# Attention scores of two heads in the two 64-row halves of TensorE's array, with the row maxima placed by DMA

## The chip, the cores and the metric

One Trainium2 chip, eight cores (two dies of four). Each core takes two of the sixteen batches and runs the same program; nothing is exchanged between them. The metric is the device time in microseconds of the slowest core. A comparison is made from several executions of each kernel.

## The reference, cut to what matters

Four layers in a row on x (16 x 256 x 128) with a context of 1601 rows. Five attentions with 16 heads of 8 dimensions take nearly all the time: self, cross (layer L0), causal self, cross (L1) and a masked cross (L2). Each is, with its own weights and norms around it,

```python
Q = (q_in @ wq + bq).reshape(B, Sq, H, dk).transpose(0, 2, 1, 3)
K = (kv_in @ wk + bk).reshape(B, Skv, H, dk).transpose(0, 2, 1, 3)
V = (kv_in @ wv + bv).reshape(B, Skv, H, dk).transpose(0, 2, 1, 3)
scores = jnp.einsum('bhqd,bhkd->bhqk', Q, K) / math.sqrt(dk)
probs = jax.nn.softmax(scores, axis=-1)
attn = jnp.einsum('bhqk,bhkd->bhqd', probs, V)
return attn.transpose(0, 2, 1, 3).reshape(B, Sq, D) @ wo + bo
```

The last layer (L3) is a linear attention without a softmax. Feed-forwards follow the second and the fourth attention.

## The kernel before

A **job** `Job(p, b)` is one attention p = 0..4 (self, cross, causal self, cross, masked cross) of one batch b = 0, 1. A job has 16 heads, taken as 8 pairs and 4 quads. A score is the product of queries and keys that are each cut into bf16 parts, so that six products of parts (`K_PART`, `Q_PART`) stand for one of full precision: 6 x 8 = 48 rows of contraction for each head (`HEAD_ROWS`). The tile `kx` holds, for a pair of heads, 48 rows of head a = 0, then 48 of head a = 1, three rows of ones (`MAX_ROW`, 96) and three rows for the mask (`MASK_ROW`, 99); the rest is filled. `qx` holds each head by itself over all these rows, the other head's 48 rows being zero, with minus the row maximum of each query, cut into three bf16 parts, in rows 96 to 98. So a score matmul gives the score less its maximum, and ScalarE only has to take the exponential.

For every quad of heads there are two passes over the keys:

- **Maxima** (tasks `mx`, `mxt`, line 1073): for each head, 128 queries and 512 keys one matmul of 96 x 128 by 512 columns into one of three banks `work` (the ring, `Ring`), and one VectorE reduction of that bank to a maximum (line 1344). A cross quad has 24 of them, and 8 short ones of 65 keys (`mxt`). `nm` (lines 1356 to 1371) makes and cuts the negated maxima; `mt` (line 1103) turns them with 8 small matmuls into partitions 96 to 98 of two work banks, and two ScalarE copies (line 1209) put them into rows 96 to 98 of `qx`. A task `mx` takes two fills of the ring, one for each head, and waits for each bank just ahead of its own matmul.
- **Scores and values**: a step `st` (line 1004) is two matmuls of 512 columns, which fill two banks (`score`), and one exponential of 1024 columns by ScalarE (line 1189). A step waits for the exponential of the step before the last. `pv` (line 1025) multiplies the exponentials of two steps with the values, eight matmuls of 256 columns in float32 in four column groups. A cross quad has 13 steps and 7 `pv` (the last of each is short); `qc` (line 1203) copies the sums.

All of it runs in the order of one list, `PLAN`, that `make_plan` writes before the program is built: it picks the next task by estimated durations (`stages`), urgencies and due times. Each engine walks that list in order and does its share, so a wait on any engine holds up all that stands behind it there. SyncE (SP) issues most DMAs; the keys of cross jobs are cut by GpSimd, stored to DRAM and spread into `kx` through GpSimd's queue (`kstore`, `kspread`, lines 829 and 1537). A task `clear` fills the rest of `kx` and the mask rows of `qx` by DMA from a tile in `hid` (lines 925 and 928). A masked job clears rows 96 to 98 of `qx` with a memset on VectorE (line 1383) ahead of its maxima.

The wait for the placed maxima stands at the first step of every quad:

```python
if (j, pair, s) == score_steps(j, pair // 2)[0]:
    pe.wait_ge(max_placed.sem, max_placed.at((j, pair // 2, 1)))
```

## Time and profile before

| | us |
|---|---|
| Median of 3 runs | 798.23 (796.94 to 799.23) |
| Profiled execution, span of the slowest core | 797.5 (others from 789.4) |
| TensorE busy | 674.8 (85%) |
| VectorE busy | 562.6 (71%) |
| ScalarE busy | 457.2 (57%) |
| GpSimd busy | 132.2 (17%) |
| Chain that ended last, TensorE's share | 44% (VectorE 13%) |
| VectorE L1344, 576 reductions | 367.0 |
| TensorE L1073, 896 matmuls of maxima | 233.0 |
| TensorE L1004, 688 matmuls of scores | 203.6 |
| TensorE L1025, 2752 records of values | 188.8 |

The profile gives no time of its own for the profiled execution beyond its span, which lies 0.7 us under the median and inside the three runs. Busy times of one engine count overlaps once. A matmul's record is longer than the time that it keeps the next one waiting, since matmuls are pipelined: the distance of starts tells the cost. L numbers are lines of the kernel. Times in a timeline or a window are microseconds from the start of the span.

### The profile page before, as it was taken

How to read it: one execution, taken by the hardware profiler on the slowest of the kernel's cores; microseconds unless marked ns; L12 is line 12 of the kernel's file. 1: busy time of each engine (PE TensorE's matmuls, PEld its weight loads, DVE VectorE, ACT ScalarE, POOL GpSimd, SP SyncE). 2: the span in 40 equal slices, each digit the busy share in tenths (PEclk: the TensorE clock that was granted, in tenths of full speed). 3: DMA queues.
4: the chain of work that ended last, by engine and by line, in shares of the span. 5: the costliest groups of instructions: out<-in, count | busy, mean ns of one | idle time of the engine just before them, and what ended most of it. 6: DMA issues, size and time to landing. Idle time of an engine off the chain costs nothing.

```text
span 797.5 us, 13987 instructions; the slowest of 8 cores (789.4 to 797.5 us)
## 1 busy us (share of the span) xinstructions
PE 674.8 (85%) x5356; PEld 299.3 (38%) x5356; DVE 562.6 (71%) x1138; ACT 457.2 (57%) x599; POOL 132.2 (17%) x182
## 2 busy tenths in 40 slices
PE   4575657999999999927799989999999899998982
PEld 2333322333354354323354433543335334332321
DVE  4532849888878977216876888868887887889804
ACT  3253420687776666811276747766776576765780
POOL 4423420032013300000000350107000220000000
PEclk8877866899999999976599999999999999999995
DMA  6899760503071600080220150643109120000000
GB/s 154 194 160 194 159 123 0 192 5 124 2 120 46 199 5 2 20 145 0 60 62 1 53 154 1 105 128 101 44 17 154 42 41 1 1 2 7 2 1 7
DMA packets 36103, 56.40 MB, mean 71 GB/s; under 512 B 2248, under 2 KB 29482, under 8 KB 35908
## 3 DMA queue, kind: packets, MB, share of 16 engines
q0 software_dynamic: 5280, 29.69, 18.3%
q1 hardware_dynamic: 30470, 24.89, 12.4%
q10 hardware_dynamic: 288, 0.95, 0.4%
q8 instruction: 42, 0.69, 0.4%
q14 instruction: 23, 0.19, 0.1%
HBM read 33.02 MB, written 20.54 MB: 67 GB/s over the span
## 4 chain that ended last, share of the span: by engine, by line
PE 44%; DVE 13%; ACT 4%; issue 3%; DMA 3%; POOL 0%; DVEq 0%; POOLq 0%; SPq 0%; ACTq 0%
PE out_bank L1025 13%; PE score L1004 12%; PE work L1073 11%; DVE part_max L1344 6%; DMA qx<-q_parts 2%; ACT probs L1189 2%; ACT qx L1209 2%; PE work L1090 1%; PE score L1008 1%; PE work L1137 1%; PE work L1144 1%; PE work L1055 1%; PE work L1103 1%; PE work L1131 1%; PE work L1110 1%
## 5 line engine op out<-in xcount | busy, mean ns | idle before, releaser
L1344 DVE TENSOR_REDUCE part_max<-work 128x1 f32<-128x512 f32 x576 | 367.0, 684 | 91.1 <-PE work L1073 88.2
L1189 ACT ACTIVATE probs<-score 128x1024 f32<-128x1024 f32 (+1 forms) x344 | 338.5, 1022 | 137.7 <-PE score L1004 120.3
L1073 PE MATMUL work<-kx,qx 96*128 96x512 bf16 (+4 forms) x896 | 233.0, 347 | 49.7 <-DMA qx<-q_parts 17.9
L1004 PE MATMUL score<-qx,kx 128*128 128x512 bf16 (+1 forms) x688 | 203.6, 394 | 5.6 <-ACT qx L1209 3.6
L1025 PE MATMUL out_bank<-probs,vx 128*9 128x256 f32 (+1 forms) x2752 | 188.8, 386 | 1.3 <-ACT probs L1189 1.1
L1073 PEld LDWEIGHTS work<-kx,qx 96*128 96x128 bf16 (+1 forms) x896 | 71.4, 101 | 183.0 <-issue 71.1
L1025 PEld LDWEIGHTS out_bank<-probs,vx 128*9 128x9 f32 (+1 forms) x2752 | 60.4, 90 | 101.3 <-issue 59.4
L1004 PEld LDWEIGHTS score<-qx,kx 128*128 128x128 bf16 (+1 forms) x688 | 64.4, 102 | 81.7 <-issue 14.7
L1209 ACT CAST qx<-work 3x512 bf16<-3x512 f32 x80 | 46.3, 578 | 51.1 <-PE work L1103 45.6
L1347 DVE TENSOR_REDUCE neg_max<-work 128x2 f32<-128x512 f32 x64 | 41.1, 686 | 39.2 <-PE work L1073 32.0
L1568 POOL TENSOR_SCALAR var_eps<-mean_var 128x2 f32<-128x2 f32 x16 | 3.6, 223 | 389.9 <-DVE mean_var L1435 389.9
L1103 PE MATMUL work<-ident_bf,max_part 128*3 128x128 bf16 x320 | 29.2, 237 | 14.5 <-DVE max_part L1371 12.2
L1103 PEld LDWEIGHTS work<-ident_bf,max_part 128*3 128x3 bf16 x320 | 20.4, 90 | 32.6 <-issue 20.8
L858 POOL TENSOR_TENSOR k_full<-k_full,k_part 128x400 f32<-128x400 f32 (+1 forms) x24 | 22.7, 945 | 59.1 <-ACT k_part L1257 59.0
L1537 POOL DMA_DIRECT2D kx<-k_parts x12 | 7.8, 656 | 130.0 <-PE score L1004 112.5
L1406 DVE RECIPROCAL recip<-work 128x16 f32<-128x16 f32 x20 | 5.1, 254 | 30.9 <-PE work L1110 30.4
L1203 ACT COPY quad_out<-out_bank 128x256 f32<-128x256 f32 x32 | 11.9, 373 | 22.1 <-PE out_bank L1025 20.1
L860 POOL TENSOR_TENSOR k_part<-k_full,k_part 128x400 bf16<-128x400 f32 (+1 forms) x24 | 22.0, 917 | 0.7
L1338 DVE TENSOR_REDUCE part_max<-work 128x4 f32<-128x260 f32 x48 | 18.3, 423 | 4.0 <-PE work L1073 2.1
L1266 ACT COPY x_t<-work 128x256 f32<-128x256 f32 x8 | 3.0, 374 | 30.7 <-PE work L1131 30.5
L1050 PE MATMUL work<-ctx_n,w_next 128*128 128x400 f32 (+1 forms) x16 | 11.1, 815 | 8.2 <-DMA ctx_n<-in_ctxT_dram 8.2
L1266 ACT COPY yt<-work 128x256 f32<-128x256 f32 x6 | 2.3, 376 | 26.3 <-PE work L1131 26.3
(135 smaller groups left out, 515.1 us busy)
## 6 DMA issues: line engine op xcount, KB each, us to landing
kx<-k_parts POOLq DMA_DIRECT2D x12, 1200.8 KB, 16.1
k_parts<-k_part POOLq DMA_DIRECT2D x6, 1200.8 KB, 7.5
k_parts<-k_part POOLq DMA_DIRECT2D x6, 800.5 KB, 6.6
ctx_n<-in_ctxT_dram SPq DMA_DIRECT2D x5, 800.5 KB, 8.4
qx<-q_parts SPq DMA_DIRECT2D x20, 192.0 KB, 4.0
k_parts<-k_part POOLq DMA_DIRECT2D x6, 400.2 KB, 5.9
q_parts<-q_part SPq DMA_DIRECT2D x10, 192.0 KB, 3.0
w_rest<-in_w_rest_dram SPq DMA_DIRECT2D x2, 930.0 KB, 8.5
```

Source lines behind the costliest of these rows:

```text
L858: ops.tensor_tensor(f, f, part[:, 0, :], ALU.subtract).then_inc(split.sem, 1)
L860: ops.tensor_tensor(part[:, 2, :], f, part[:, 1, :], ALU.subtract).then_inc(split.sem, 1)
L1004: last = nc.tensor.matmul(score[n % 2][0:m, x, :, :], kx[k, j.b][:, pr, 128 * tl:128 * tl + m], qx[j.b][:, 2 * pr:2 * pr + 2, :], start=Tr ...
L1025: last = nc.tensor.matmul(out_bank[HEAD_SUMS * h4:HEAD_SUMS * h4 + VW, :], vx[k, j.b][0:m, tl, 4 * quad + h4, :], probs[0:m, slot, pair if ...
L1073: return nc.tensor.matmul(o_, qx[j.b][0:rows, h, 128 * i:128 * i + 128], kx[k, j.b][0:rows, h // 2, at:at + n], start=True, stop=j.p != CA ...
L1103: last = nc.tensor.matmul(banks[x][MAX_ROW:MAX_ROW + 3, at:at + 128], max_part[:, slot, i, 2 * x + a, :], ident_bf[:], start=True, stop=Tr ...
L1189: nc.scalar.activation(probs[0:m, n % PROB_SLOTS, :, :, :], score[n % 2][0:m], ACT.Exp).then_inc(probs_ready.sem, 1)
L1203: nc.scalar.copy(sums[:, quad, :], out_bank[:]).then_inc(quad_copied.sem, 1)
L1209: nc.scalar.copy(qx[j.b][MAX_ROW:MAX_ROW + 3, h:h + 2, :], work[ring.bank(fill)][MAX_ROW:MAX_ROW + 3, :].rearrange("p (h n) -> p h n", h=2 ...
L1338: nc.vector.tensor_reduce(part_max[:, slot, a::2, :, MCHUNKS], s[:, 0:2 * QT * MTAIL].rearrange("q (p i n) -> q p i n", p=2, i=QT), AX_X, ...
L1344: nc.vector.tensor_reduce(part_max[:, slot, h4, i, c:c + 1], s[:], AX_X, ALU.max).then_inc(free, 1)
L1347: nc.vector.tensor_reduce(neg_max[:, slot, :, h4:h4 + 1], s[:].rearrange("q (i n) -> q i n", i=QT), AX_X, ALU.max, negate=True).then_inc(f ...
```

## The change

The two heads of a pair go into the two halves of the array. Head a = 0 has rows 0 to 63 and head a = 1 rows 64 to 127: 48 rows of parts, three rows for the mask (`MASK_ROW` = 48) and three for the maxima (`MAX_ROW` = 51). `qx` holds a pair, not a head, so it has half the size. A matmul of maxima takes one half with 51 rows (54 in the masked job); the two heads' matmuls stand behind each other and write to different banks. A step of scores is four matmuls of 256 columns, two in each half. The pair of work banks is now waited for ahead of both matmuls. `mt` is two matmuls into one bank and one copy of 12 partitions; a new task `mp` then places the three rows of each head with a DMA of its own, four for a quad, on SP. The filled rows are written by VectorE (`set_rows`), all 128 partitions of `kx` and `qx`, the constant of each row being taken from sums over the identity; the DMAs from `hid` and the memset of masked jobs are gone. The planner's durations change, and with them the order.

```diff
-MAX_ROW = 2 * HEAD_ROWS
-MASK_ROW = MAX_ROW + 3
+HALF = 64
+MASK_ROW = HEAD_ROWS
+MAX_ROW = MASK_ROW + 3
+ALL_ROWS = MAX_ROW + 3
...
     if name == "mx":
-        return [("pe", 0.86 if j.p == CAUSAL else 0.43), ("dve", 1.2)]
+        return [("pe", 0.7 if j.p == CAUSAL else 0.26), ("dve", 1.28)]
...
+    if name == "mp":
+        return [("sp", 4 * DMA_ISSUE), ("dma", DMA_LATENCY)]
...
+                elif name == "mp":
+                    quad = task[2]
+                    slot = max_slot((j, quad))
+                    wait_apart(sp, max_turned.sem, max_turned.at((j, quad)))
+                    for h4 in range(4):
+                        at = HALF * (h4 % 2) + MAX_ROW
+                        sp.dma_start(qx[j.b][at:at + 3, 2 * quad + h4 // 2, :], max_rows[3 * h4:3 * h4 + 3, slot, :])\
+                            .then_inc(max_placed[slot].sem, 16)
...
                     if (j, pair, s) == score_steps(j, pair // 2)[0]:
 
-                        pe.wait_ge(max_placed.sem, max_placed.at((j, pair // 2, 1)))
+                        placed = max_placed[max_slot((j, pair // 2))]
+                        pe.wait_ge(placed.sem, placed.at((j, pair // 2)))
...
                         m = tile_rows(tl) if k == CROSS else 128
-                        last = nc.tensor.matmul(score[n % 2][0:m, x, :, :], kx[k, j.b][:, pr, 128 * tl:128 * tl + m],
-                                                qx[j.b][:, 2 * pr:2 * pr + 2, :], start=True, stop=j.p != CAUSAL)
...
+                        for a in range(2):
+                            half = slice(HALF * a, HALF * a + ALL_ROWS)
+                            last = nc.tensor.matmul(score[n % 2][0:m, a, x, :], kx[k, j.b][half, pr, 128 * tl:128 * tl + m], qx[j.b][half, pr, :],
+                                                    start=j.p != CAUSAL, stop=j.p != CAUSAL or x == 1, tile_position=(HALF * a, 0))
...
+                    def max_scores(o_, pair, a, i, at, n, stop=True):
+                        half = slice(HALF * a, HALF * a + rows)
+                        return nc.tensor.matmul(o_, qx[j.b][half, pair, 128 * i:128 * i + 128], kx[k, j.b][half, pair, at:at + n],
+                                                start=j.p != CAUSAL, stop=stop, tile_position=(HALF * a, 0))
 
                     for a in range(2):
                         ring.wait_free(pe, fills[a])
...
+                    elif k == CROSS:
+                        last = [max_scores(banks[a][:], pair, a, i, MCHUNK * c, MCHUNK) for a in range(2)]
...
-                    for x in range(2):
-                        ring.wait_free(pe, fills[x])
-                        for a in range(2):
-                            for i in range(QT):
-                                at = (a * QT + i) * 128
-                                last = nc.tensor.matmul(banks[x][MAX_ROW:MAX_ROW + 3, at:at + 128], max_part[:, slot, i, 2 * x + a, :], ident_bf[:],
-                                                        start=True, stop=True, tile_position=(0, MAX_ROW))
-                        last.then_inc(full[x], 1)
+                    for i in range(QT):
+                        last = nc.tensor.matmul(banks[0][0:12, 128 * i:128 * i + 128], max_part[:, slot, i, :, :].rearrange("p h c -> p (h c)"),
+                                                ident_bf[:], start=True, stop=True)
+                    last.then_inc(full[0], 1)
...
+                    nc.scalar.copy(max_rows[:, slot, :], bank[0:12, 0:SQ]).then_inc(max_turned.sem, 1)
...
+            def set_rows(tile, which):
+
+                words = tile.bitcast(F32)
+                return nc.vector.tensor_copy(words, two_ones[:, which:which + 1].to_broadcast([128, words.shape[1]]))
...
+                if name == "clear":
+                    set_rows(kx_flat[k, b][:], 0).then_inc(keys_set[k][b], 1)
```

The order moves with it. On TensorE, in the last job (masked cross, second batch), these are the matmuls from the turning of the third quad's maxima to that quad's first steps. Before:

```order
L1103 MATMUL work<-ident_bf,max_part 3x128 x8
L1025 MATMUL out_bank<-probs,vx 9x256 x4
L1073 MATMUL work<-kx,qx 128x512 x2
L1004 MATMUL score<-qx,kx 128x512 x2
L1073 MATMUL work<-kx,qx 128x512 x2
```

and now:

```order
L1111 MATMUL work<-ident_bf,max_part 12x128 x2
L1039 MATMUL out_bank<-probs,vx 9x256 x4
L1083 MATMUL work<-kx,qx 128x512 x10
L1021 MATMUL score<-qx,kx 128x256 x8
L1083 MATMUL work<-kx,qx 128x512 x2
L1021 MATMUL score<-qx,kx 128x256 x4
L1039 MATMUL out_bank<-probs,vx 9x256 x8
```

Between the turned maxima and the first score that needs them stood one pair of maxima (two matmuls of 512 columns), and now stand five pairs.

On SP, where the first cross job begins (its first batch), before:

```order
L956 DMA qx<-q_parts 48x8x256 x2
L896 DMA w_rest<-in_w_rest_dram 128x1860 x2
L871 DMA rows<-in_rows_dram 128x2304
L902 DMA ctx_n<-in_ctxT_dram 128x1601
L829 DMA q_parts<-q_part 128x3x256
```

and now:

```order
L959 DMA qx<-q_parts 48x8x256 x2
L905 DMA w_rest<-in_w_rest_dram 128x1860 x2
L885 DMA rows<-in_rows_dram 128x2304
L967 DMA qx<-max_rows 3x256 x20
L911 DMA ctx_n<-in_ctxT_dram 128x1601
L967 DMA qx<-max_rows 3x256 x4
```

The four small DMAs of the first cross quad stand right behind the three large loads of the remaining weights.

## Rows read from the trace of the kernel before

**Rows 1.** The page's first line.
```profile
span 797.5 us, 13987 instructions; the slowest of 8 cores (789.4 to 797.5 us)
```
**Rows 2.** Windows: length, busy PE, PEld, DVE, ACT, POOL, clock, DMA share, GB/s.
```profile
164.40:225.10 60.70, 60.12 (x519) 22.79 (x518) 50.14 (x94) 45.80 (x56) 12.90 (x17) 1.00 0.14 44
225.10:313.50 88.40, 84.50 (x697) 42.16 (x698) 71.96 (x150) 61.34 (x83) 14.49 (x21) 0.98 0.36 83
...
359.80:426.80 67.00, 55.92 (x340) 27.08 (x339) 51.19 (x113) 25.81 (x37) 1.86 (x4) 0.76 0.13 36
426.80:505.80 79.00, 75.53 (x657) 30.96 (x656) 63.48 (x124) 53.49 (x69) 20.28 (x28) 0.98 0.18 54
505.80:597.30 91.50, 88.68 (x759) 38.41 (x760) 74.87 (x144) 64.17 (x82) 19.95 (x28) 1.00 0.35 83
597.30:696.40 99.10, 93.30 (x801) 43.47 (x802) 80.09 (x146) 65.75 (x82) 9.76 (x4) 0.98 0.28 50
696.40:762.50 66.10, 61.33 (x527) 23.57 (x528) 55.54 (x119) 43.57 (x51) 1.88 (x4) 0.97 0.01 3
...
0.00:116.90 116.90, 65.36 (x371) 33.97 (x371) 55.35 (x107) 40.94 (x68) 45.02 (x64) 0.77 0.82 168
```
**Rows 3.** Windows: one cross quad with nothing else beside it.
```profile
562.40:581.63 19.23, 18.91 (x175) 7.23 (x178) 16.64 (x32) 14.18 (x16) 0.00 (x0) 1.00 0.01 2
```
**Rows 4.** Timeline of that quad: start, us, engine, line, operation, count, idle before.
```profile
568.95 0.11 PEld L1073 LDWEIGHTS work<-kx,qx 96*128 96x128 bf16 x2 [0.43 <-issue]
...
569.38 2.59 DVE L1344 TENSOR_REDUCE part_max<-work 128x1 f32<-128x512 f32 x4 [0.23 <-PE work L1073]
569.40 1.03 PE L1004 MATMUL score<-qx,kx 128*128 128x512 bf16 x4
570.03 1.94 ACT L1189 ACTIVATE probs<-score 128x1024 f32<-128x1024 f32 x2 [0.88 <-PE score L1004]
...
570.26 0.60 PE L1073 MATMUL work<-kx,qx 96*128 96x512 bf16 x2
...
570.79 1.05 PE L1025 MATMUL out_bank<-probs,vx 128*9 128x256 f32 x16
...
571.78 0.42 PE L1073 MATMUL work<-kx,qx 96*128 96x65 bf16 x8
```
**Rows 5.** Groups by line and form: ScalarE's copies that place the maxima.
```profile
L1209 ACT CAST qx<-work 3x512 bf16<-3x512 f32 x80 | 46.3, 578 | 51.1 <-PE work L1103 45.6 <-ACT k_part L1257 0.4 <-ACT qx L1209 0.4
```
**Rows 6.** DMA issues: engine, count, KB each, median us to landing.
```profile
kx<-hid SPq DMA_DIRECT2D x2, 800.5 KB, 26.4
...
q_parts<-q_part SPq DMA_DIRECT2D x10, 128.0 KB, 2.1
...
rows<-in_rows_dram SPq DMA_DIRECT2D x1, 1152.0 KB, 11.7
```
**Rows 7.** Timeline: SP's issues of two DMAs.
```profile
111.74 1.25 SPq L956 DMA_DIRECT2D qx<-q_parts  x2
```
**Rows 8.** Chain in order of time: the longest piece of it.
```profile
340.27 18.75 DMA qx<-q_parts
```
**Rows 9.** Timeline: GpSimd and VectorE at the same time.
```profile
96.11 3.27 POOL L1555 TENSOR_TENSOR k_full<-k_full,k_part 2x1601 f32<-2x1601 f32 x1
96.45 3.08 DVE L1377 CAST q_part<-q_full 128x256 bf16<-128x256 f32 x1
```
**Rows 10.** Timeline: two memsets on VectorE, at the start and in a masked job.
```profile
3.47 1.76 DVE L1304 MEMSET qx<- 128x2048 f32 x1 [0.38 <-issue]
...
534.85 1.76 DVE L1383 MEMSET qx<- 3x2048 f32 x1 [0.48 <-issue]
```
**Rows 11.** Windows: TensorE's clock, columns as in rows 2.
```profile
138.00:140.00 2.00, 1.04 (x3) 0.41 (x3) 2.00 (x5) 0.15 (x1) 0.00 (x0) 0.50 0.00 0
...
144.00:146.00 2.00, 2.00 (x7) 0.64 (x6) 1.82 (x5) 0.87 (x2) 0.00 (x0) 0.60 0.43 125
...
762.50:777.40 14.90, 13.49 (x130) 3.78 (x130) 0.00 (x0) 12.97 (x15) 0.00 (x0) 1.00 0.00 1
```

176 lines of the change are left out of this document (84 added, 92 removed).

## The prediction

> **What bounds the kernel now.** The span is 797.5 us on the slowest core, and all eight lie within 8.1 us of each other [rows 1], so no die is disturbed and the slowest core stands for the rest. I read the windows next. In the six long stretches of cross attention, 484.8 us together, TensorE is busy for 93 to 99% of the time, VectorE for 80 to 84%, ScalarE for less, and the clock is full or nearly so [rows 2]. TensorE sets the pace there. In the one quad with nothing else beside it (19.23 us) TensorE is busy 18.91 us, VectorE 16.64, ScalarE 14.18 [rows 3]: VectorE is the second limit, and only 2.6 us below the first. That small distance is the main number of this prediction.
>
> The timeline of that quad shows how the matmuls add up [rows 4]. One round starts at 568.95 and the next work of its kind at 571.78: 2.83 us. Four score matmuls and the next pair of maxima start 0.86 apart (569.40 to 570.26), which is 0.215 a matmul of 512 columns; the values take 0.99 (570.79 to 571.78). VectorE's four reductions take 2.59, idle 0.23 before them.
>
> **What the halves save on TensorE.** A cross quad has 24 matmuls of maxima and 13 steps of two matmuls of 512 columns. Now each pair of maxima may run side by side, and a step is two pairs of 256 columns. No operation of the trace uses the two row halves, so I bound it: 0.215 for a pair or a step if the halves overlap fully, 0.43 if not at all. The nearest row is the values, in four column groups: 16 records of 256 columns in 0.99 us, where 16 in a row would take 1.72 at the 0.107 that 256 columns cost the scores. So groups of columns overlap, and I take 0.23 for groups of rows. So 12 x 0.23 + 13 x 0.23 for maxima and steps, 6.5 x 0.99 for the values and some 0.35 for the short tail and the turned maxima: 12.5 us a quad instead of 18.9. Each half needs its own weights: a step loads four times 128 columns where it loaded twice. The row on that is the tail of the maxima, eight matmuls of 65 columns with eight loads in 0.42 us, at most 0.053 each [rows 4], so four loads take 0.21 and hide behind the 0.215. The Trainium skill speaks against this step: TensorE: Matmul & The Clock Gate (LDWEIGHTS, loading the stationary operand) gives a load as its columns over 1.2 GHz, 107 ns for 128, so four would take 0.43 and the scores would gain nothing; by it the quad would need 15.1 us of TensorE, which still lies under VectorE's 16.64, and the sum below would not change. The measured load decides.
>
> **What VectorE then allows.** The reductions do not change. With TensorE at 12.5 us and ScalarE at 14.18 less about 0.8 (two copies of 0.578 become one [rows 5]), VectorE's 16.64 is the floor. It isn't reached, for two reasons in the program. Both banks must now be free ahead of a pair, so with three banks a pair can only start when the first reduction of the pair before has ended; a reduction starts 0.43 after the first matmul (568.95 to 569.38 [rows 4]), 0.5 with the signal, against about 0.61 that VectorE still has to work. And TensorE works its list in order. I stepped one quad of the new order through with 0.23, 0.99, 0.61 a reduction and 0.95 an exponential: three of the twelve pairs come late, each just behind a `pv` of 0.99, by 0.5, 0.55 and 0.36 us. 16.64 + 1.4 = about 18.1 us a quad instead of 19.23, VectorE at 92%.
>
> Over the six stretches VectorE is busy 50.14 + 71.96 + 63.48 + 74.87 + 80.09 + 55.54 = 396.1 us [rows 2]. Two memsets of 1.76 in the masked jobs go [rows 10]: 392.6. At 92% this needs 427 us, at the 86.5% of the lone quad before (16.64 of 19.23) 454. Projections, feed-forwards and value projections stand between the pairs in four of the six stretches and are all in the list's order, so I take 90%: 436, **49 us less** than 484.8 (between 31 and 58).
>
> **The placed maxima.** They used to be two copies by ScalarE. Now: one copy, four DMAs issued by SP, and their flight. In the order rows five pairs of maxima stand between the turning and the first score, where one stood. By my walk the first step is due 5.8 us after the turned maxima. The path costs about 1.05 on ScalarE (up to one exponential ahead of the copy, and the copy), 4 x 0.62 for the issues [rows 7], and 2.1, the shortest flight in the trace [rows 6]: 5.65. It just fits. What can go wrong are the flights: small DMAs that meet a spread of keys have taken up to 18.75 us [rows 8]. That one had many pieces and a small one needs only a few turns, so I charge 0.25 a cross quad, **6 us more** (0 to 48). Behind the waiting SP stand the stores of queries and loads of context; their due times in the list are long ahead. TensorE's wait for the maxima holds up everything behind it, the next maxima too, so VectorE runs dry after one pair.
>
> **At one place it can't fit.** The four DMAs of the first cross quad stand behind the three loads of the remaining weights on SP's queue (order rows), of which the last landed 11.7 us after its issue [rows 6]. Five or six pairs of maxima (1.22 each) cover some 7 of it: **4 us more** (0 to 8).
>
> **The front**, 0 to 117 us, waits mostly for DMA (share 0.82 [rows 2]). Two fills of 800 KB each, 26.4 us in flight [rows 6], go, and the spreads beside them get that time. Against that, VectorE writes two `kx` of 6404 words in a row: by the memset of 2048 words in 1.76 [rows 10] 5.5 us each, by twice that 11. They stand between the splits of the second batch's keys and ahead of the first maxima. The first job's scores now also wait for SP, which has the second job's key spread ahead of them. I net this at **3 us more** (8 less to 12 more). The pages of the skill have a rule here: SBUF — State Buffer (two separate sides) says that VectorE and GpSimd take a shared pair of ports in turn, each for a whole instruction, if VectorE copies float32 within SBUF. The trace has the collision: a cast that takes far less elsewhere took 3.08 us under a GpSimd operation of 3.27 [rows 9]. By that rule the two fills would hold GpSimd's key splits in the same stretch; it is rival 4.
>
> **The rest.** The stretch 359.8 to 426.8 has its clock at 0.76 and waits in a chain of short work [rows 2]; what the halves save there, the flights of the causal job's maxima take back: 0. The end (762.5 to 777.4) is steps and values alone, 14.9 us with ScalarE busy 12.97 [rows 11]: **2 us less**.
>
> **Sum:** -49 + 6 + 4 + 3 - 2 = -38; 797.5 - 38 = 759.5, and the median lies 0.7 above the profiled span: **760 us**.
>
> **Rivals.**
>
> 1. *The wait for placed maxima takes the place of the one removed* (ends slower). Place: the first step of every quad, with VectorE dry behind it. For it: 5.65 against 5.8 leaves nothing, and in the last job's second quad only three pairs stand between (its order has the same form). Against it: most of the run has an idle DMA (0.01 to 0.36 [rows 2]). Price: 24 cross quads times the lateness beyond what I charged. From 1.6 us a quad (38 / 24) the kernel is no faster. At 1 us: 784; at 2.25: 814. Chance 0.20, of which 0.06 beyond the turning point.
> 2. *The halves don't run side by side*, so the change doesn't do what it says. TensorE's matmuls are as long as before, each pair holds two banks for 0.43 instead of 0.215, and the flights, loads and front (13) stay: some 805 us. For it: no row shows row halves. Against it: the column groups overlap. The skill's same page (packing small matmuls) has four row tiles at 3.07 times the speed of one; by it the sum stands. Chance 0.07.
> 3. *The clock falls.* TensorE would have work for 12.5 of 18.1 us. With maxima alone, busy 1.04 of 2.00 us, the clock stood at 0.50, and it rose where TensorE was busy 2.00 of 2.00; with steps and values alone it stayed at 1.00 for 14.9 us [rows 11]. At half clock a quad would take 25 us of TensorE, but then TensorE is busy without a gap, which is what brought the clock back. It costs nothing until the mean is under 12.5 / 19.2 = 0.65; at 0.6 throughout, 24 x 1.6 = 38 and no gain, about 798. Chance 0.04, half of it gain, half within or beyond no change.
> 4. *The fills hold GpSimd*: two fills of 5.5 us delay the first cross keys by that: 11 more, 771. Chance 0.05.
>
> **How the numbers follow.** A measurement of this kernel tells 0.3% (2.4 us) from no change. The forecast case (VectorE paces, 735 to 778) has 0.64. Faster is 0.64 + 0.14 + 0.02 + 0.05 = 0.85; rival 1 beyond its point (0.06), rival 2 (0.07) and the other half of rival 3 (0.02) make 0.15, of which I give 0.03 to within 0.3% of no change: same 0.03, slower 0.12. The range starts at 730 (58 less by VectorE at 92%, 8 by the front, 2 at the end, no lateness: 730) and ends at 793, rival 1 short of its turning point. Outside stand rival 2, the far part of rival 1, half of rival 3 and some 0.03 below.
>
> **What would show it.** Right: in a lone cross quad VectorE over 90% busy with reductions ending most of TensorE's waits; four score matmuls starting within 0.25 us; first steps of quads not led by a wait on the maxima's DMAs of more than 0.3 us, but for the first cross quad, some 4 us; the clock at 0.9 or more in the six stretches. Wrong: score matmuls of a step 0.1 us apart throughout (rival 2), a quad's first score led by microseconds on `qx<-max_rows` (rival 1), a clock of 0.5 to 0.7 in lone quads (rival 3), GpSimd's first key splits 5 us or more apart (rival 4).

## The result, and the profile after

The change makes the kernel **slower: 879.14 us** (median of 4 runs, 878.02 to 880.40) against 798.73 before on the same chip, a ratio of 1.102 (95% interval 1.100 to 1.104). The forecast was 760, between 730 and 793, faster with a chance of 0.85. Its sign, its value and its range all missed. Now and then an execution of any of these kernels is slower, with the cores of one die at a lower clock; the medians count such runs and the ratios leave them out.

First the page's first line and the busy times of the kernel after, then its cores.

```profile
span 877.3 us, 15234 instructions; the slowest of 8 cores (852.0 to 877.3 us)
## 1 busy us (share of the span) xinstructions
PE 609.3 (69%) x5730; PEld 259.2 (30%) x5740; DVE 566.7 (65%) x1142; ACT 420.4 (48%) x559; POOL 139.1 (16%) x183
```
```profile
die 0 (median of its cores): 865.7 us, clock 0.790
die 1 (median of its cores): 872.1 us, clock 0.785
```

TensorE does less (609.3 us for 674.8), ScalarE does less, VectorE nearly the same, and no engine is busy for more than 69% of the span. The second view is the one that stands out: the mean granted clock is 0.79 on every core. The kernel before had 0.91 (0.906 on its slowest core, 0.912 on the median of either die). Both dies and all cores show it, so it belongs to the program.

The windows of the kernel after, between the same tasks as those of [rows 2], with the same columns:

```profile
0.00:132.60 132.60, 70.00 (x398) 33.62 (x398) 68.91 (x130) 36.96 (x64) 50.99 (x63) 0.63 0.67 134
180.60:242.40 61.80, 50.26 (x574) 18.90 (x574) 50.19 (x94) 41.32 (x49) 8.19 (x11) 0.89 0.14 43
242.40:347.80 105.40, 83.93 (x715) 33.39 (x720) 72.50 (x146) 55.83 (x78) 14.06 (x21) 0.79 0.33 70
392.60:460.60 68.00, 43.74 (x290) 20.76 (x292) 47.16 (x104) 18.45 (x29) 2.81 (x6) 0.65 0.13 27
460.60:547.40 86.80, 72.19 (x752) 26.14 (x754) 68.47 (x142) 53.58 (x70) 20.52 (x29) 0.90 0.18 60
547.40:655.70 108.30, 79.91 (x838) 35.17 (x838) 73.07 (x142) 60.25 (x78) 20.72 (x30) 0.84 0.32 71
655.70:775.30 119.60, 86.69 (x886) 43.12 (x885) 79.41 (x151) 61.71 (x78) 10.10 (x5) 0.83 0.24 43
775.30:842.90 67.60, 52.21 (x580) 20.07 (x580) 51.94 (x113) 41.14 (x48) 1.88 (x4) 0.82 0.01 4
842.90:857.70 14.80, 12.28 (x156) 4.13 (x156) 0.00 (x0) 12.76 (x15) 0.00 (x0) 0.88 0.01 3
```

The six stretches of cross attention (windows 2, 3 and 5 to 8) take 549.5 us instead of 484.8: 65 us more where 49 less were forecast. VectorE is busy for 395.6 of them, 72%, not 90%, at a clock of 0.79 to 0.90 where it was 0.97 to 1.00. The front gives another 16 (the first of these windows' tasks ends at 180.6 instead of 164.4). The stretch 392.6 to 460.6 and the end are what they were, within 1 us. 65 + 16 is the whole loss of 80, within 1 us.

How much of this is the clock? The trace's record of the clock cuts the six stretches at its changes. The first row sums the 22 windows at full clock, the second the 16 at 1.2 GHz; the windows behind them are a quad wholly at full clock and its neighbour:

```profile
sum 375.46, PE 303.96 PEld 130.47 DVE 290.98 ACT 250.35 POOL 50.25; mean PE 13.82 PEld 5.93 DVE 13.23 ACT 11.38 POOL 2.28
sum 174.09, PE 121.25 PEld 46.36 DVE 104.63 ACT 63.51 POOL 25.22; mean PE 7.58 PEld 2.90 DVE 6.54 ACT 3.97 POOL 1.58
```
```profile
639.40:655.70 16.30, 13.73 (x188) 5.69 (x188) 14.45 (x29) 13.13 (x16) 2.14 (x4) 1.00 0.05 7
620.20:639.40 19.20, 16.39 (x188) 6.27 (x188) 15.46 (x30) 12.98 (x15) 0.00 (x0) 0.82 0.01 2
```

VectorE is busy for 78% of the parts at full clock and 60% of those at half clock. At 78% the work of the half-clock parts would have taken 135 us instead of 174, so I estimate 39 us for the low clock, and rather less, as 19 us of the two long waits shown further down lie in the same parts. The forecast's 90% was missed at full clock too. This one quad comes near it (14.45 of 16.30 us, 89%); another, 775.3 to 793.0, has 82%, and the stretches as a whole stay at 78%.

The costliest groups of the kernel after (line, engine, names, count, busy and mean ns, idle before and who ended it):

```profile
L1364 DVE TENSOR_REDUCE part_max<-work 128x1 f32<-128x512 f32 x576 | 368.3, 685 | 112.1 <-PE work L1083 109.8 <-issue 0.2 <-DVE att L1423 0.2
L1197 ACT ACTIVATE probs<-score 128x1024 f32<-128x1024 f32 (+1 forms) x344 | 335.8, 1023 | 202.3 <-PE score L1021 193.9 <-ACT max_rows L1219 2.5 <-ACT k_part L1266 0.7
...
L1083 PE MATMUL work<-kx,qx 48*128 48x512 bf16 (+4 forms) x896 | 158.0, 384 | 129.2 <-DVE part_max L1364 89.5 <-DMA qx<-q_parts 18.8 <-DVE neg_max L1367 7.4
L1021 PE MATMUL score<-qx,kx 54*128 54x256 bf16 (+1 forms) x1376 | 141.8, 308 | 50.9 <-DMA qx<-max_rows 42.9 <-ACT probs L1197 6.9
```

TensorE waits 89.5 us for VectorE's reductions ahead of maxima while VectorE waits 109.8 us for those maxima: each waits for the other, which is a hand-over that is too tight and no engine's limit. And the scores wait 42.9 us for the placed maxima.

The halves themselves work. A timeline at full clock:

```profile
631.75 0.39 PE L1083 MATMUL work<-kx,qx 51*128 51x512 bf16 x2
631.76 0.54 PEld L1021 LDWEIGHTS score<-qx,kx 54*128 54x128 bf16 x8
...
631.98 0.60 PE L1021 MATMUL score<-qx,kx 54*128 54x256 bf16 x8
...
632.51 1.05 PE L1039 MATMUL out_bank<-probs,vx 128*9 128x256 f32 x16
```

A pair of maxima holds the next work back by 0.23 us (631.75 to 631.98), as the forecast had it, and two steps by 0.53 (to 632.51), 0.27 each, where two took 0.86 before [rows 4]. The loads of the weights hide behind this:

```profile
L1021 PEld LDWEIGHTS score<-qx,kx 54*128 54x128 bf16 (+1 forms) x1376 | 65.3, 104 | 115.8 <-DMA qx<-max_rows 46.5 <-issue 26.7 <-ACT probs L1197 25.9
```

The Trainium skill, TensorE: Matmul & The Clock Gate (LDWEIGHTS), gives a load as its columns over 1.2 GHz, 107 ns for 128. The trace agrees on a single load, 104 ns on the mean. But loads overlap each other: eight take 0.54 us and not eight times 0.104, and the 1376 of this row keep their part of the engine busy for 65.3 us, less than half of their sum.

At half clock the same pair looks like this, in a run of five pairs that the new order puts ahead of the first cross scores:

```profile
154.96 0.61 PE L1083 MATMUL work<-kx,qx 48*128 48x512 bf16 x2 [0.85 <-DVE part_max L1364]
155.58 1.29 DVE L1364 TENSOR_REDUCE part_max<-work 128x1 f32<-128x512 f32 x2 [0.17 <-PE work L1083]
...
156.42 0.61 PE L1083 MATMUL work<-kx,qx 48*128 48x512 bf16 x2 [0.85 <-DVE part_max L1364]
157.04 1.29 DVE L1364 TENSOR_REDUCE part_max<-work 128x1 f32<-128x512 f32 x2 [0.17 <-PE work L1083]
```

One pair every 1.46 us, in which VectorE works 1.29. TensorE may start only when both banks are free: 0.84 after the reductions began, when the first of two is done. The next reduction begins 0.62 after that, and 0.84 + 0.62 = 1.46. At full clock it begins 0.42 after:

```profile
629.06 0.39 PE L1083 MATMUL work<-kx,qx 48*128 48x512 bf16 x2
...
629.48 1.29 DVE L1364 TENSOR_REDUCE part_max<-work 128x1 f32<-128x512 f32 x2 [0.76 <-PE work L1083]
```

That makes 1.26 in all, less than the 1.29 of work, and the wait is hidden.

The waits for placed maxima are few. Timeline rows of TensorE, with the idle time ahead of each in brackets:

```profile
50.26 0.61 PE L1021 MATMUL score<-qx,kx 54*128 54x256 bf16 x4 [4.27 <-DMA qx<-max_rows]
59.82 0.61 PE L1021 MATMUL score<-qx,kx 54*128 54x256 bf16 x4 [6.47 <-DMA qx<-max_rows]
70.78 0.61 PE L1021 MATMUL score<-qx,kx 54*128 54x256 bf16 x8 [2.82 <-DMA qx<-max_rows]
114.05 1.03 PE L1021 MATMUL score<-qx,kx 54*128 54x256 bf16 x8 [5.72 <-DMA qx<-max_rows]
562.79 0.61 PE L1021 MATMUL score<-qx,kx 54*128 54x256 bf16 x4 [11.68 <-DMA qx<-max_rows]
670.94 0.61 PE L1021 MATMUL score<-qx,kx 54*128 54x256 bf16 x4 [11.82 <-DMA qx<-max_rows]
```

Four stand in the front, 19.3 us together, where the DMA engines are busiest, and two near 12 us in later cross jobs. The first of these two in the chain of waits (start, length, what), and TensorE's clock in it (a window):

```profile
547.23 15.51 DMA qx<-max_rows
562.75 0.05 issue
562.79 0.61 PE score L1021 x4
```
```profile
551.00:562.00 11.00, 0.12 (x2) 0.00 (x0) 1.29 (x2) 0.00 (x0) 0.00 (x0) 0.58 1.03 129
```

The four DMAs were issued from 545.18 on, and GpSimd issued a spread of cross keys at 545.23. The DMA engines are full (share 1.03) and the 6 KB of maxima have landed 15.5 us after the last of their issues.

### The profile page after: what moved, and what is told of

Same layout as the page of the kernel before. It is cut to its first block, busy times and chain, and to the rows that moved or that the text cites. A ratio compares the mean times of both kernels' runs of the same rounds, so it can differ in the third digit from the quotient of the medians.

```text
span 877.3 us, 15234 instructions; the slowest of 8 cores (852.0 to 877.3 us)
## 1 busy us (share of the span) xinstructions
PE 609.3 (69%) x5730; PEld 259.2 (30%) x5740; DVE 566.7 (65%) x1142; ACT 420.4 (48%) x559; POOL 139.1 (16%) x183
## 4 chain that ended last, share of the span: by engine, by line
PE 42%; DVE 25%; issue 7%; DMA 7%; ACT 4%; SPq 1%; POOL 0%; DVEq 0%; POOLq 0%; ACTq 0%
DVE part_max L1364 17%; PE out_bank L1039 14%; PE work L1083 12%; PE score L1021 6%; DMA qx<-max_rows 4%; DMA qx<-q_parts 3%; ACT probs L1197 2%; PE work L1090 1%; PE work L1069 1%; DVE part_max L1358 1%; PE work L1145 1%; PE work L1152 1%; PE work L1159 1%; SPq L967 1%; DVE neg_max L1367 1%
## 5 line engine op out<-in xcount | busy, mean ns | idle before, releaser
L1364 DVE TENSOR_REDUCE part_max<-work 128x1 f32<-128x512 f32 x576 | 368.3, 685 | 112.1 <-PE work L1083 109.8
L1083 PE MATMUL work<-kx,qx 48*128 48x512 bf16 (+4 forms) x896 | 158.0, 384 | 129.2 <-DVE part_max L1364 89.5
L1039 PE MATMUL out_bank<-probs,vx 128*9 128x256 f32 (+1 forms) x2752 | 202.9, 413 | 8.5 <-issue 4.1
L1021 PE MATMUL score<-qx,kx 54*128 54x256 bf16 (+1 forms) x1376 | 141.8, 308 | 50.9 <-DMA qx<-max_rows 42.9
L1083 PEld LDWEIGHTS work<-kx,qx 48*128 48x128 bf16 (+1 forms) x896 | 43.0, 97 | 259.9 <-issue 150.4
L1021 PEld LDWEIGHTS score<-qx,kx 54*128 54x128 bf16 (+1 forms) x1376 | 65.3, 104 | 115.8 <-DMA qx<-max_rows 46.5
L1219 ACT CAST max_rows<-work 12x256 bf16<-12x256 f32 x40 | 14.1, 353 | 56.1 <-PE work L1111 55.6
L872 POOL TENSOR_TENSOR k_full<-k_full,k_part 128x400 f32<-128x400 f32 (+1 forms) x24 | 26.4, 1100 | 68.9 <-ACT k_part L1266 68.5
L1231 ACT COPY vx<-work 128x512 f32<-128x512 f32 (+2 forms) x18 | 8.8, 491 | 39.4 <-PE work L1069 39.2
L877 POOL CAST k_part<-k_full 128x400 bf16<-128x400 f32 (+1 forms) x32 | 19.3, 617 | 1.9 <-POOL k_full L872 1.4
L1069 PE MATMUL work<-w_rest,ctx_n 128*128 128x128 f32 (+1 forms) x104 | 19.3, 336 | 0.4 <-ACTq L1234 0.4
```

The costliest lines, as they stand in the source:

```text
L872: ops.tensor_tensor(f, f, part[:, 0, :], ALU.subtract).then_inc(split.sem, 1)
L877: ops.tensor_copy(part[:, int(label[4]), :], f).then_inc(split.sem, 1)
L1021: last = nc.tensor.matmul(score[n % 2][0:m, a, x, :], kx[k, j.b][half, pr, 128 * tl:128 * tl + m], qx[j.b][half, pr, :], start=j.p != CAUS ...
L1039: last = nc.tensor.matmul(out_bank[HEAD_SUMS * h4:HEAD_SUMS * h4 + VW, :], vx[k, j.b][0:m, tl, 4 * quad + h4, :], probs[0:m, slot, a, pair ...
L1069: last = nc.tensor.matmul(banks[0][0:m, x * D:(x + 1) * D], src[:, 128 * tl:128 * tl + m], wv[j.p], start=True, stop=True)
L1083: return nc.tensor.matmul(o_, qx[j.b][half, pair, 128 * i:128 * i + 128], kx[k, j.b][half, pair, at:at + n], start=j.p != CAUSAL, stop=sto ...
```

## The experiments

Four theories stood after this. **A**: TensorE, with less to do, idles and so loses its clock. **B**: the placing by DMA costs the time, and the clock falls in its waits. **C**: the new order of the list, with its runs of maxima. **F** (formed later): the wait for both banks. The table has all runs, with the mean granted clock over the cores of the profiled execution. The ratio is to the kernel before on the same chip; since its median lay between 797.6 and 801.3 us there, runs are compared by the ratio, in points of per cent (one point is 8 us).

| run | us | ratio (95%) | clock |
|---|---|---|---|
| after | 879.1 | 1.102 (1.100 to 1.104) | 0.79 |
| no_placing | 840.7 | 1.051 (1.046 to 1.055) | 0.80 |
| order_before | 837.6 | 1.052 (1.048 to 1.056) | 0.82 |
| wait_by_bank | 853.3 | 1.066 (1.062 to 1.070) | 0.80 |
| order_by_bank | 823.0 | 1.029 (1.026 to 1.032) | 0.82 |
| order_no_placing | 825.8 | 1.032 (1.029 to 1.036) | 0.83 |
| order_by_bank_no_placing | 805.8 | 1.006 (1.003 to 1.010) | 0.83 |
| rows_full_bare | 800.8 | 1.000 (0.998 to 1.003) | 0.87 |
| before_less_work | 765.2 | 0.956 (0.952 to 0.960) | 0.91 |
| before_48_rows | 1053.6 | 1.301 (1.297 to 1.306) | 0.69 |
| filler | 943.2 | 1.178 (1.170 to 1.186) | 0.80 |
| maxima_twice | 942.2 | 1.178 (1.172 to 1.184) | 0.79 |
| filler_full_rows | 907.5 | 1.138 (1.135 to 1.140) | 0.87 |
| maxima_full_rows | 881.4 | 1.106 (1.104 to 1.108) | 0.84 |
| scores_full_rows | 897.6 | 1.128 (1.122 to 1.133) | 0.82 |
| scores_halved | 798.5 | 1.000 (0.996 to 1.004) | 0.89 |
| both_halved_in_place | 795.1 | 0.992 (0.988 to 0.997) | 0.84 |
| scores_front_mended | 798.6 | 0.999 (0.996 to 1.001) | 0.90 |
| both_front_mended | 790.8 | 0.990 (0.987 to 0.992) | 0.85 |

**Taking the placing away** (no_placing):

```diff
-                elif name == "mp":
...
-                        placed = max_placed[max_slot((j, pair // 2))]
-                        pe.wait_ge(placed.sem, placed.at((j, pair // 2)))
```


> Leaves out the four DMAs of every quad that place the maxima, and the wait of the scores for them; the exponentials are then taken of scores without their maximum. Everything else, the list's order too, is the kernel after. Theory A (TensorE, with half the matmul columns to do, idles between the pairs of maxima that VectorE paces, the granted clock drops to 1.2 GHz for over 40% of the run, and at that clock a pair takes 1.46 us instead of 1.24): the waits seen on the maxima's DMAs were 42.9 us and two of them (11.7 and 11.8) pulled the clock down behind them, so 30 to 55 us less than 879, still over 820 and slower than before, mean granted clock under 0.85 (it was 0.785). Theory B (the placed maxima are the cause: their waits, and the clock falls only in consequence of those waits): the whole loss goes, 800 or less, and the mean clock comes back to 0.9 or more.

5.1 points less (41 us), and the clock hardly moved. B is worth that, and the low clock is not its consequence. The first cross quad ends 2.6 us after that of the kernel before, where it was 16.2 after: nearly all of the late front is the placing.

**More work for TensorE** (filler), to test A:

```diff
+                    ring.wait_free(pe, fills[0])
+                    if name == "mx" and k == CROSS:
+                        for _ in range(2):
+                            max_scores(banks[0][:], pair, 0, i, MCHUNK * c, MCHUNK)
+                    ring.wait_free(pe, fills[1])
```


> Keeps the change whole and adds work: once the first of a pair's two banks is free, two matmuls of 512 columns (64 rows) that the pair itself overwrites go into it, ahead of the wait for the second bank, in the cross maxima only. They lie under a reduction that VectorE is still doing. 288 pairs less the tails x 2 x 0.215 us = some 120 us more TensorE work at full clock. Theory A: TensorE stays busy, the mean clock goes from 0.785 to 0.9 or more, and the kernel gets faster by doing more: 790 to 830. Theory B (waits of the placing): the waits of 42.9 us stay, and the rest costs what it did: within 10 us of 879. Theory C (the list's order, or the wait for both banks ahead of a pair): added work ahead of the second wait can only make it slower, 880 to 900.

The clock stayed at 0.80 and the ratio went up by 7.6 points (61 us), more than any of the three theories had expected. A window of this run shows the point:

```profile
632.00:654.00 22.00, 22.00 (x112) 6.99 (x113) 12.74 (x20) 7.14 (x8) 10.33 (x15) 0.50 0.43 131
```

TensorE is busy for all of the 22 us, and the clock is at 0.50. The run maxima_twice issues each pair twice instead:

> The change, with each pair of cross maxima issued twice in a row into its banks (the second overwrites the first), behind the wait for both: the same number of columns more as two fillers of 512, but in the path between the second bank's release and the next reduction. Theory A: the clock rises too (0.85 or more), but a pair now takes 0.44 at full clock behind the wait, as long as it does at half clock in the kernel after, so VectorE idles some 0.2 a pair as it does there: 820 to 870, between the kernel after and the one with fillers. Theory B or C: 880 to 930, slower than the kernel after by the added 0.2 us of 260 pairs.

942 us and 0.79: the same answer, and again slower than expected by any theory.

**Less work for TensorE, nothing in halves** (before_less_work), the other test of A:

```diff
-    last = nc.tensor.matmul(score[n % 2][0:m, x, :, :], kx[k, j.b][:, pr, 128 * tl:128 * tl + m],
-                            qx[j.b][:, 2 * pr:2 * pr + 2, :], start=True, stop=j.p != CAUSAL)
+    cols = 128 if k == CROSS else SQ
+    last = nc.tensor.matmul(score[n % 2][0:m, x, :, 0:cols], kx[k, j.b][:, pr, 128 * tl:128 * tl + m],
+                            qx[j.b][:, 2 * pr:2 * pr + 2, 0:cols], start=True, stop=j.p != CAUSAL)
```


> The kernel before, with the score matmuls of the cross jobs over half the queries only (256 columns instead of 512; the rest of the bank keeps older scores, so half of the probabilities come from those). All waits, the order, the DMAs and the other engines' work are those of before; TensorE has 26 x 0.107 = 2.8 us less to do in a cross quad of 19.2, and nothing is in halves or placed. Theory A: part of the gain is lost to the clock, or all of it: the mean granted clock falls below before's 0.912, to 0.87 or less, and the time lies at 790 or above instead of the 798 - 20 x 1.5 = 768 that VectorE would allow. Theories B and C (the placing, or the wait for two banks and the order): nothing of either is in this kernel, so it gets faster, 765 to 785, with the clock at 0.9.

765 us with the clock at 0.91. Theory A fell on both sides: more work didn't bring the clock back, less work didn't take it away. Idling costs clock as well (0.58 in the window 551 to 562 above), but it isn't the whole of it. The run shows besides that the forecast was right about what bounds the kernel before: 2.8 us less TensorE work in each of 24 cross quads gave 36 us.

**Rows** (theory D, formed here): the clock might follow how many of the array's rows a matmul spans. The same filler over 128 rows (filler_full_rows: `qx[j.b][:, pair, ...]`, `kx[k, j.b][:, pair, ...]` in place of a half, without a tile position):

> As the filler run (943), but the two filler matmuls of a cross pair span all 128 rows of the array instead of 64; columns, place and time are the same, and the pair overwrites them as before. Two fillers of 64 rows left the mean clock at 0.78 to 0.81 though TensorE was busy for 82% of the span, so being busy is not what the granted clock follows. Theory D: it follows how much of the array is at work, and matmuls of 51 to 54 rows in one half at a time don't keep it up. By D the same filler over 128 rows lifts the mean clock to 0.88 or more and the time falls to 820 to 870. Rival E: the clock has nothing to do with the rows (say the order of the list, in which maxima stand in runs): clock 0.80 and 930 to 945 as with the other filler.

Clock 0.87 instead of 0.80 and 4.0 points less than the other filler, with the same columns at the same place. It is slower than expected, and slower than the kernel after: TensorE has 0.43 us more to do for each pair. The maxima themselves over 128 rows:

> The kernel after, with the two cross maxima matmuls of a pair over all 128 rows of the array, one after the other (the two heads' products are then summed, so the maxima are those of the sum), as long on TensorE as in the kernel before; scores stay in halves, maxima are still placed by DMA, the order is that of after. Theory D: the mean clock comes back to 0.88 or more, and the time lies at 815 to 850 (798 plus the 38 that the placing costs, less what the scores save). Rival E (order, two-bank wait): the clock stays near 0.79 and the pair takes 0.2 us longer: 900 or more.

The clock rose to 0.84, less than I expected, and the time stayed: what the clock gave, the longer matmuls behind the wait for both banks seem to have taken. The scores over 128 rows:

> The mirror of the run on the maxima: the cross score matmuls over all 128 rows (the two heads' scores summed), four of 256 columns one after the other a step, 0.43 us as before the change; maxima stay in halves. Theory D: the clock falls in runs of maxima, which stay in halves, so it is little better than after: 0.78 to 0.84, time 860 to 890. If instead the clock is at 0.88 or more and the time under 850, it is the scores' halves that pull it down.

Clock 0.82, and 2.6 points slower than the kernel after, a little outside the range. Rows given back to either pass raise the clock, the maxima's (0.84) more than the scores' (0.82), and neither saves time here.

The strongest test came with before_48_rows, the kernel before with another number of rows and the same columns, order, waits and DMAs:

```diff
-    kx[k, j.b][:, pr, 128 * tl:128 * tl + m], qx[j.b][:, 2 * pr:2 * pr + 2, :]
+    kx[k, j.b][0:HEAD_ROWS, pr, 128 * tl:128 * tl + m], qx[j.b][0:HEAD_ROWS, 2 * pr:2 * pr + 2, :]
...
-                    rows = 128 if masked(j) else MAX_ROW
+                    rows = HEAD_ROWS
```


> The kernel before, with its maxima and scores contracted over rows 0 to 47 only, instead of 96 to 128 (so the second head of each pair, the placed maxima and the key mask drop out of the products). Order, waits, DMAs, columns and the number of matmuls are those of before. Theory D (the granted clock follows the rows at work in the array): the mean clock falls from 0.91 to 0.86 or less and the kernel gets slower, 815 or more, though nothing else is changed. Rival E (rows don't matter): 798 within 3, clock 0.91.

30% slower by the ratio, with a clock of 0.69. Its windows: the stretch of [rows 2]'s first row, and 20 us of a later cross job.

```profile
180.30:268.90 88.60, 88.09 (x519) 27.39 (x520) 50.36 (x94) 46.62 (x57) 12.87 (x17) 0.67 0.12 32
```
```profile
500.00:520.00 20.00, 20.00 (x90) 6.51 (x89) 6.75 (x16) 6.51 (x9) 0.00 (x0) 0.50 0.01 1
```

The same 519 matmuls in 88.6 us instead of 60.7. TensorE is busy for 20.00 of 20.00 us and the clock stays at 1.2 GHz, though never idle. The Trainium skill, TensorE: Matmul & The Clock Gate (Part 1), says that activity releases the clock; here TensorE's busy time does not, and the measurement decides. In the kernel before, half of each head's 96 rows held zeros for the other head: rows with zeros in them held the clock up. The edit changes values too, since rows 0 to 47 of a pair's second head are those zeros and nothing of it is left. Values alone are no rival, though: the filler's window above has the clock at 0.50 with true queries and keys in every half, over 48 to 54 rows.

**The order** (order_before), by before's numbers in `stages`:

```diff
-        return [("pe", 0.7 if j.p == CAUSAL else 0.26), ("dve", 1.28)]
+        return [("pe", 0.86 if j.p == CAUSAL else 0.43), ("dve", 1.2)]
...
```


> The kernel after, whole, with the numbers of the kernel before for maxima, turned maxima, steps and values in the table that sets the order (the placing and its latency stay in it). Theory C/E (the new order, with its runs of maxima, costs the time): 850 or less. Theory D (rows of the array): within 10 us of 879, clock 0.77 to 0.80.

5.0 points less, clock 0.82. The scores' waits for placed maxima went from 42.9 to 24.9:

```profile
L1021 PE MATMUL score<-qx,kx 54*128 54x256 bf16 (+1 forms) x1376 | 136.8, 298 | 31.6 <-DMA qx<-max_rows 24.9 <-ACT probs L1197 5.3
```

**The wait for both banks** (wait_by_bank):

```diff
-                    for a in range(2):
-                        ring.wait_free(pe, fills[a])
+                    ring.wait_free(pe, fills[0])
+                    if name == "mxt" or k == SELF:
+                        ring.wait_free(pe, fills[1])
...
-                        last = [max_scores(banks[a][:], pair, a, i, MCHUNK * c, MCHUNK) for a in range(2)]
+                        first = max_scores(banks[0][:], pair, 0, i, MCHUNK * c, MCHUNK)
+                        ring.wait_free(pe, fills[1])
+                        last = [first, max_scores(banks[1][:], pair, 1, i, MCHUNK * c, MCHUNK)]
```


> The kernel after, with one edit: in a cross pair of maxima the first head's matmul starts when its own bank is free and only the second waits for the second bank, as before the change. So far the runs gave: order 42 us (838 with before's numbers), placing 38 (841 without), clock 0.79 to 0.87 with full-row fillers but no time back. Theory F (the wait for both banks costs VectorE the refill: 0.17 us idle a pair, 0.05 at full clock, 288 pairs, 24 lone or shared quads): 15 to 40 us less, 840 to 865; VectorE's idle time on maxima under 90 us (112). Rival: order and placing alone make the loss, and the second half's wait behind the first only ends the overlap: 870 to 890.

3.6 points less at nearly the same clock, though the second matmul now waits for its bank alone. VectorE's idle time ahead of the maxima's reductions fell from 112.1 to 95.1 us, less than expected. Then in pairs and all three:

> Before's numbers in the table and the wait bank by bank, in the kernel after. Theory F: 838 (order_before) less 10 to 30: 808 to 828. Rival (the two edits remedy the same thing, VectorE dry between pairs): 830 to 838.

1.029: 7.3 points less than the kernel after, where the two alone make 8.6.

> Before's numbers in the table, and no maxima placed (exponentials of bare scores). If order (-42) and placing (-38) are separate losses, they add: 879 - 80 = 799, within 8, the time of the kernel before. If the order hurts because it puts runs of maxima ahead of the first score to cover the placing's latency, then with the placing gone most of it is counted twice: 815 to 835.

1.032: these two overlap more, 7.0 points where the two alone make 10.1. The placing costs 5.1 points in the new order and 2.0 in the old one.

> All three taken back: before's numbers, wait bank by bank, no placing. What is left of the change is the halves (TensorE's shorter work), the one copy instead of two, and the fills on VectorE. If the clock (0.79 to 0.82) costs nothing by itself, the forecast's 49 us of gain must now show: 750 to 770. If the low clock eats the gain: 785 to 805, with a mean clock still under 0.85.

1.006, clock 0.83. All three back give 9.6 of the 10.2 points, not the 13.7 of their sum, and not the forecast's gain. The sums over its six stretches, 19 windows at full clock and 13 at 1.2 GHz:

```profile
sum 388.14, PE 341.71 PEld 146.23 DVE 316.87 ACT 263.44 POOL 66.76; mean PE 17.98 PEld 7.70 DVE 16.68 ACT 13.87 POOL 3.51
sum 88.74, PE 77.85 PEld 30.60 DVE 53.22 ACT 43.36 POOL 6.21; mean PE 5.99 PEld 2.35 DVE 4.09 ACT 3.34 POOL 0.48
```

VectorE is busy for 82% at full clock and 60% at half. Its 370 us of work would take 411 us at the forecast's 90% and took 477. By the shares, I estimate that 24 of these 66 us are the low clock and 42 are the distance from 82% to 90% at full clock. So the last run of this line spans all rows with the maxima (which nothing uses here):

> The run order_by_bank_no_placing (806, clock 0.83) with the cross maxima over all 128 rows instead of 48 in one half; each of the two matmuls of a pair keeps its columns and its wait. Two full-row matmuls can't run side by side, so TensorE has up to 0.2 us more a pair. Theory D: the clock rises to 0.88 or more, and as before's front and causal stretch run faster too the time is 770 to 795. Rival E: clock 0.83 and the time 806 or more.

Clock 0.87 and 1.000, missing the expected 770 to 795: 0.6 points less, although TensorE's matmuls can no longer overlap. The gain in clock is worth a little more than the overlap was. In the layout that follows, the same comparison comes out the other way.

**A layout without the DMAs.** Here the maxima's rows begin at 32 and 96, and ScalarE copies the turned maxima straight into them. The heads' 48 rows lie at 0 to 31 and 35 to 50 of each half, `qx` holds each head by itself again, a spread of queries takes four DMAs, and two small ones zero the maxima's rows:

```diff
+MAX_ROW = 32
+HEAD_PARTS = [(0, 0, MAX_ROW), (MAX_ROW + 3, MAX_ROW, HEAD_ROWS)]
...
+                    for a in range(2):
+                        row, h = HALF * a + MAX_ROW, 4 * quad + a
+                        nc.scalar.copy(qx[j.b][row:row + 3, h:h + 3:2, :], bank[row:row + 3, :].rearrange("p (h n) -> p h n", h=2))\
+                            .then_inc(max_placed.sem, 1)
```

Both have before's numbers in the table and wait bank by bank; scores_halved keeps the maxima over all rows.

> A kernel with half of the change: maxima over all 128 rows, one matmul a head and a wait for each bank, as before; scores in the two halves. The maxima's rows lie at 32 and 96, so ScalarE copies them straight from PSUM (two copies a quad) and nothing is placed by DMA; the rows are zeroed by two small DMAs with each spread of queries; before's numbers in the table. TensorE has some 16 us a cross quad instead of 18.9, as in before_less_work, which took 765 with a clock of 0.91. Theory D: scores in halves lower the clock somewhat, 0.86 to 0.90, and the time is 770 to 795, faster than before. Rival (the fills on VectorE and the four more DMAs of a spread eat it): 798 to 815.

> The same kernel with the maxima in halves too: the whole change, but for the placing by DMA, the order and the wait for both banks. It does all of the reference's work. Order_by_bank_no_placing left only the maxima out and took 806; with a second copy of 0.58 us on ScalarE a quad and two more DMAs a spread: 800 to 820, clock 0.81 to 0.84. If halved maxima cost the clock (D), it is 10 us or more slower than scores_halved.

798.5 (no change; 770 to 795 was the hope) and 795.1 (0.8% faster than before, where 800 to 820 was expected). The two differ in one thing, the rows of the maxima: over 54 in place of 128 the clock falls from 0.89 to 0.84, and the kernel is 0.8 points faster and not 10 us slower. So halved maxima pay here, clock and all. Why the second kernel is faster than order_by_bank_no_placing, which does less, was not taken apart. Two edits to the front follow: ScalarE fills the second batch's keys, and the zeroing is issued ahead of the wait for the stored queries.

> both_halved_in_place (795) with two edits: the fill of the second batch's cross keys is done by ScalarE (idle there) instead of VectorE, and the zeroing of the maxima's rows is issued ahead of the wait for the stored queries, and not at all in the first job. If the late front and the late third job come from these (two fills of 6404 words in a row, six DMAs a spread): first cross quad within 4 us of before, third job 12 late instead of 16, 785 to 792, faster than the kernel before by 1% or more. If they come from the low clock there: 793 to 797.

> scores_halved (798.5) with the same two edits. If the edits work: 787 to 795, clock 0.89. Whether halved maxima pay at a clock of 0.84 is read from the pair: under both_front_mended if TensorE is the bound at either clock, over it by 2 to 6 us if the shorter maxima outweigh the clock, as in the pair before them.

790.8 and 798.6, the second outside its range of 787 to 795 and no better than without the edits. The pair repeats the one before it: with the maxima in halves too, the clock is 0.85 in place of 0.90 and the ratio 0.9 points lower. **both_front_mended is 1.0% faster than the kernel before** (0.987 to 0.992) and does all of the reference's work. Its groups:

```profile
L1372 DVE TENSOR_REDUCE part_max<-work 128x1 f32<-128x512 f32 x576 | 362.4, 684 | 85.8 <-PE work L1077 82.7
...
L1016 PE MATMUL score<-qx,kx 54*128 54x256 bf16 (+1 forms) x1376 | 137.8, 291 | 6.0 <-ACT probs L1198 4.6 <-ACT qx L1222 0.7
```

No score waits for a DMA, and VectorE's wait for maxima is 27 us shorter than in the kernel after. The first cross quad is 3.8 us late instead of 7.7, but `Job(3, 0)`, which the expectation calls the third job, is as late as it was (16.2 us at its first quad), so that part failed: the edits mended the front and not that stretch.

## Why the prediction was wrong

- **What bounds the kernel before: right.** before_less_work gave 36 us for TensorE's work alone.
- **The halves on TensorE: right.** 0.23 us a pair (0.23 forecast), 0.27 a step (0.23). Rival 2 is out. The argument on loads took 0.053 us, the distance of two loads, for the length of one; a load is 0.104 long here and they overlap, which came to the same.
- **"VectorE at 90% in the six stretches": wrong, and the step that failed** (72%, +65 us where -49 stood). It carried one quad, stepped through, over to all of them. One quad wholly at full clock shows 89% and another 82%, and over the stretches VectorE reached 78% at full clock and 60% at half clock. With order, banks and placing taken back it is still 82% at full clock, and the highest share of any of these runs is 86% (352.75 of 411.40 us in both_front_mended, its parts at full clock). What keeps VectorE from 90% at full clock was not taken apart.
- **Rival 3, the clock: given 0.04, and it came.** Its argument was that at half clock TensorE is busy without a gap, "which is what brought the clock back", and that nothing is lost until the mean is under 0.65. before_48_rows refutes the first half: busy 20.00 of 20.00 us at 0.50. The mean of 0.79 in the kernel after already costs, because it is no even 0.79: it is stretches at 1.2 GHz, in which VectorE waits 0.17 us a pair, between stretches at full clock. The row of [rows 11] that seemed to show a recovery by being busy had matmuls over 96 and 128 rows in it. The clock is a part of the miss and not the whole: by the estimate above 39 us or less, of the 114 between -49 and +65.
- **"Both banks must be free": seen, and its price about right.** The walk found 1.4 us a quad, 34 us over 24 quads; waiting bank by bank gives 3.6 points, some 29 us, over the run.
- **The order** was taken from the list as given, and its run of five pairs was booked as cover for the placing. Before's order is 5.0 points (40 us) faster with the placing still in it. Why was not taken apart further: 18 us fewer waits for placed maxima and a clock higher by 0.03 are what the profile shows.
- **The placed maxima: +6, range 0 to 48.** The mechanism was right (rival 1) and the size off: 42.9 us of waits, worth 41. Few quads wait, and long; the walk looked for an even lateness in every cross quad and left out the self quads of the front. By rival 1 alone the kernel would not have been slower than before: 41 in place of 6 turns -38 into -3.
- **The first cross quad behind the weights' load: +4, wrong.** Its DMAs were issued at 153.12 and the first score stood at 159.71, behind five pairs of maxima, with no wait for them. The front's four waits stood in the self quads ahead of it.
- **The front: +3, measured +16.** Without the placing it is 2.6, so 14 are the placing's, and the fills on VectorE and what they hold up cost no more than the forecast's 3. Rival 4 (11 more from the fills) is out.
- **The stretch of the causal jobs: 0, right** (67.0 and 68.0). **The end: -2, wrong by 2** (14.9 and 14.8): its steps go by ScalarE's exponentials.

That the kernel is slower than before is accounted for: order, banks and placing together make 9.6 of 10.2 points. How much of each is a matter of the low clock stays open, since taking them back left it at 0.83. The gain that failed to come, 45 us between 760 and order_by_bank_no_placing, is accounted for in part: some 24 us by the estimate on its stretches are the low clock, and the rest is VectorE's share at full clock, whose cause stays open. Rows are shown to lower the clock (0.91 to 0.69 in the kernel before, 30% slower), but what that costs depends on what TensorE saves by it: the maxima over all rows were 0.6 points faster in one kernel and 0.8 and 0.9 slower in the layout without the DMAs.

## What to carry to other kernels

Count the array's rows before you halve them: a matmul over fewer rows saves no time by itself, and in a kernel on TensorE it lowers the granted clock, so price both. Here two half-row matmuls side by side still won, by 0.9 points at a clock of 0.85 in place of 0.90. Read the clock of the stretches when a kernel got slower and no engine is busier, and then read the busy share of the next limit in the parts at full clock alone: that tells how much the clock can be blamed for. Don't carry the share that one lone quad reaches over to stretches with other work in them. And when a change comes with a new order, a new wait and a new DMA, time each of them alone and together: here their costs overlap, and a form without two of them and with maxima placed by a copy is faster than the kernel before, where the whole change was 10% slower.

## What the runs showed of the hardware

- The granted clock stood at 0.50 with TensorE busy for 20.00 of 20.00 us when its maxima and scores spanned 48 rows, and at 0.91 on the mean when the same matmuls spanned 96 and 128, partly zeros. With 54 rows in place of 128 for the maxima alone it went from 0.89 to 0.84.
- Two matmuls of 512 columns in the two row halves, with loads of their own, hold the next one back by 0.23 us, where one over all rows does by 0.215.
- A load of 128 columns is 0.104 us long on the mean, and loads overlap: eight in 0.54 us.
- Four DMAs of 1.5 KB had landed 15.5 us after the last was issued, beside a spread of keys issued on another queue at the same moment with the DMA engines' share at 1.03. Stores of 128 KB in the kernel before took 2.1 us at the median [rows 6].
